# A ring of split tiles that grows from four to seven slots in every hop, and two chunks of hop 1 turned by blocks over DRAM

## The chip, the cores and the metric

The kernel runs on one core of a Trainium2 chip. The metric is the device time of one execution in microseconds. Before the change three executions gave 251.08, 250.04 and 250.26 us, a median of 250.26 us. The execution that the profiler recorded took 250.16 us, of which the span from the first to the last instruction is 248.4 us; the other 1.8 us lie around the span.

## The reference

Two graph layers on 2048 nodes with 128 features each, with a dense 2048 x 2048 matrix `A`:

```
h = relu(A @ (x @ W1) + b1);  h = relu(A @ (h @ W2) + b2);  x = layernorm(x + h)
f = (A @ x @ V1 + A @ A @ x @ V2 + A @ A @ A @ x @ V3) / 3;  out = layernorm(x + f)
```

`W1`, `W2`, `V1`, `V2`, `V3` are 128 x 128. Everything is float32.

## The kernel before

`A` is multiplied with 2048 x 128 operands five times: five **hops**, 0 to 4. The transposed matrix is loaded once, in hop 0, and stays in SBUF. A hop makes 4 **chunks** of 512 output columns, each as 16 **tiles** (k = 0 to 15): a tile is 128 rows of the transposed matrix by 512 columns, 256 KB. To keep float32 accuracy, each tile and each operand is split into a high part (the value rounded to fp32r) and a low part (the rest), and a tile costs TensorE three matmuls of 512 columns: `high x low`, `high x high`, `low x high` (`tile_products`, lines 519, 520, 529). The 64 tiles of hop 0 are numbered below in the order of their loads, so chunk 0 has tiles 0 to 15 and chunk 1 tiles 16 to 31.

**The ring.** One tile in four keeps its split in SBUF from hop 0 on (resident). The other twelve of a chunk are split anew in each hop: ScalarE (ACT) copies the tile to a slot of `ring_high` (line 722), VectorE (DVE) subtracts to make `ring_low` (line 854), TensorE uses both. Such a tile is an **item**; items are numbered through the program, 0 to 246 (a few of them are sums rather than tiles, "wide" items). The ring has 4 slots, so ACT can be at most 4 items ahead of TensorE: it waits until TensorE has used the item that held the slot before. In hop 4 alone, from the eighth tile on, three blocks of the operand that nobody reads any more are slots as well, 7 in all (`DEEP_FROM`, `used_before`, `slot_of`).

**What sets the order.** Each engine runs its own instructions in program order. TensorE runs a list of steps (`STEPS`: tiles in `tile_order`, with the wide items put in). Other work of ACT and DVE is placed between items: `visits(n)` runs ahead of item n. The place is reckoned by `room_after`: the first item whose slot is free only once TensorE has passed a given point. With a ring of 4 that is 4 items further than TensorE's point, with 7 it is 7 items further. So the work stands, by the ring's rules, as soon after TensorE's point as ACT could get there if it is always a full ring ahead.

**After a chunk** its sum in PSUM is copied by ACT to `chunk_t` (`evacuate`, visited at `room_after` of the chunk's end; in hop 0 the copy adds the bias and the relu). Then it must be transposed or multiplied:

- `post` on TensorE, 4 steps after the chunk's last tile: in hops 0 and 3 four 128 x 128 matmuls with `W2` or `V3` (line 494), else four transposes (line 496). It waits for ACT's copy (`chunk_evacuated`). TensorE's later steps stand behind it.
- or, for the chunks in `BY_BLOCKS`, without TensorE: DVE turns 32 x 32 blocks (line 751), SyncE stores them to DRAM (`store_blocks`, line 391) and loads them back in four strips (`load_rows`, line 402), and after the number of steps that the table gives, ACT or DVE picks the result up.

The result becomes the next hop's operand: `operand_tiles` splits it (ACT line 666, DVE line 803), in hops 1 and 4 after the residual (line 765) and the normalisation. In hop 0 ACT splits at the same visit as the post.

**Loads.** SyncE issues the tiles of hop 0 in order, waiting for the tile sixteen before it (line 379), and `W2` with the biases ahead of tile 20. ACT's copy of a tile in hop 0 waits for that tile's own semaphore: `adj_in1_6` is chunk 1's seventh streamed tile, k = 8, so tile 24.

**Start.** TensorE runs 7 throw-away matmuls (`warm`, line 558) on `chunk_t`, which DVE clears first (line 835), and then the products x @ W1 as their parts land (line 465).

## Time and profile before

| what | value |
|---|---|
| median of three executions | 250.26 us |
| the profiled execution | 250.16 us |
| its span | 248.4 us |
| TensorE busy | 242.4 us (98% of the span) |
| VectorE busy | 202.2 us (81%) |
| ScalarE busy | 191.6 us (77%) |
| DMA | 25.28 MB, nearly all of hop 0's loads in the first 52 us |

How to read it: PE is TensorE's matmuls and PEld its weight loads, which run beside them. ACT is ScalarE, DVE VectorE, POOL GpSimd, SP SyncE. Matmuls are pipelined, so the recorded lengths of successive matmuls overlap; the pace is read from their starts. A name such as L519 is line 519 of the kernel. An engine's idle time in square brackets at the end of a row is the time that it had nothing to do before that instruction, and what released it.

### The profile page before, as it was taken

What the parts mean: (1) busy time and instruction counts of PE and PEld (TensorE: products, weight loads), DVE (VectorE), ACT (ScalarE), POOL (GpSimd) and SP (SyncE); (2) the same over time, 40 slices, a digit from 0 to 9 for tenths busy, and PEclk for the clock granted to TensorE, in tenths of its full rate; (3) what the DMA queues carried; (4) which work ended last, traced back from release to release, by engine and by line L of the source; (5) the groups of instructions that cost most, each with busy time, mean ns of one, the idle gap of its engine ahead of it and who ended that gap; (6) DMA issues with size and microseconds to landing.
All of it is one profiled execution on the core that took longest, in us unless ns stands there. A gap on an engine that the chain in (4) does not pass through costs nothing.

```text
span 248.4 us, 3724 instructions
## 1 busy us (share of the span) xinstructions
PE 242.4 (98%) x1118; PEld 202.1 (81%) x1118; DVE 202.2 (81%) x385; ACT 191.6 (77%) x337; POOL 15.9 (6%) x25
## 2 busy tenths in 40 slices
PE   8999999999999999999999999999999999999992
PEld 8888888888888888888888888888888888888881
DVE  0797999796878989897897878786886879888945
ACT  2898998887769878879778777867677798678752
POOL 1000000000003030311000000000000000011322
PEclk9999999999999999999999999999999999999998
DMA  7999999940000000000033121200340300304012
GB/s 234 362 396 383 386 387 387 393 184 0 0 3 1 1 0 3 0 0 0 1 112 63 43 42 54 33 0 1 72 90 11 84 0 3 78 16 119 0 47 82
DMA packets 31556, 25.28 MB, mean 102 GB/s; under 512 B 20400, under 2 KB 21296, under 8 KB 31408
## 3 DMA queue, kind: packets, MB, share of 16 engines
q1 hardware_dynamic: 31248, 24.72, 30.6%
q10 hardware_dynamic: 288, 0.33, 0.4%
q8 instruction: 9, 0.15, 0.3%
q14 instruction: 11, 0.09, 0.1%
HBM read 21.63 MB, written 3.41 MB: 101 GB/s over the span
## 4 chain that ended last, share of the span: by engine, by line
PE 97%; DVE 1%; POOL 0%; issue 0%; DVEq 0%; POOLq 0%
PE filters L519 19%; PE filters L520 19%; PE filters L529 19%; PE pair L519 10%; PE pair L529 10%; PE pair L520 10%; PE weighted L494 2%; PE filters L558 1%; PE pair L465 1%; PE turned L496 1%; PE turned L465 0%; PE weighted L465 0%; PE filters L554 0%; PE weighted L548 0%; PE weighted L542 0%; PE weighted L543 0%
## 5 line engine op out<-in xcount | busy, mean ns | idle before, releaser
L854 DVE TENSOR_TENSOR ring_low<-adj,ring_high 128x512 fp32r<-128x512 f32 x221 | 146.3, 686 | 27.1 <-ACT ring_high L722 25.4
L722 ACT ACTIVATE ring_high<-adj 128x512 fp32r<-128x512 f32 x221 | 136.1, 629 | 29.4 <-PE filters L520 10.8
L519 PE MATMUL filters<-ring_high,operand_low 128*128 128x512 f32 x137 | 54.5, 398 | 0.0
L529 PE MATMUL filters<-ring_low,operand_high 128*128 128x512 f32 x137 | 53.5, 390 | 0.0
L520 PE MATMUL filters<-ring_high,operand_high 128*128 128x512 f32 x137 | 53.3, 389 | 0.0
L519 PE MATMUL pair<-ring_high,operand_low 128*128 128x512 f32 x84 | 32.8, 391 | 0.0
L529 PE MATMUL pair<-ring_low,operand_high 128*128 128x512 f32 x84 | 32.7, 390 | 0.0
L520 PE MATMUL pair<-ring_high,operand_high 128*128 128x512 f32 x84 | 32.7, 389 | 0.0
L529 PEld LDWEIGHTS filters<-ring_low,operand_high 128*128 128x128 f32 x137 | 25.7, 188 | 5.6 <-DVE ring_low L854 0.2
L520 PEld LDWEIGHTS filters<-ring_high,operand_high 128*128 128x128 f32 x137 | 25.8, 188 | 5.3 <-issue 0.2
L519 PEld LDWEIGHTS filters<-ring_high,operand_low 128*128 128x128 f32 x137 | 25.7, 188 | 5.3 <-issue 0.2
L446 POOL TENSOR_TENSOR rstd<-moments,exponent 128x2 f32<-128x2 f32 x14 | 13.7, 978 | 224.8 <-DVE moments L782 224.8
L681 ACT ACTIVATE nodes<-nodes,shift,rstd 128x128 f32<-128x128 f32 x30 | 14.2, 487 | 8.5 <-DVE shift L793 8.4
L519 PE MATMUL filters<-resident_high,operand_low 128*128 128x512 f32 x48 | 18.7, 390 | 0.0
L529 PE MATMUL filters<-resident_low,operand_high 128*128 128x512 f32 x48 | 18.7, 390 | 0.0
L529 PEld LDWEIGHTS pair<-ring_low,operand_high 128*128 128x128 f32 x84 | 15.8, 188 | 3.6 <-DVE ring_low L854 0.3
L520 PE MATMUL filters<-resident_high,operand_high 128*128 128x512 f32 x48 | 18.7, 389 | 0.0
L520 PEld LDWEIGHTS pair<-ring_high,operand_high 128*128 128x128 f32 x84 | 15.8, 188 | 3.3
L519 PEld LDWEIGHTS pair<-ring_high,operand_low 128*128 128x128 f32 x84 | 15.8, 188 | 3.2
L854 DVE TENSOR_TENSOR operand_low<-adj,operand_high 128x512 fp32r<-128x512 f32 x18 | 11.9, 682 | 1.5 <-ACT operand_high L722 1.0
L722 ACT ACTIVATE operand_high<-adj 128x512 fp32r<-128x512 f32 x18 | 10.9, 625 | 1.0 <-PE filters L520 0.7
L859 DVE TENSOR_TENSOR resident_low<-resident_raw,resident_high 128x512 fp32r<-128x512 f32 x16 | 11.0, 685 | 0.0
(112 smaller groups left out, 265.7 us busy)
## 6 DMA issues: line engine op xcount, KB each, us to landing
adj<-a_t SPq DMA_DIRECT2D x48, 256.0 KB, 9.6
resident_raw<-a_t SPq DMA_DIRECT2D x16, 256.0 KB, 9.8
scratch<-turned_blocks SPq DMA_DIRECT2D x9, 256.0 KB, 2.0
turned_rows<-scratch SPq DMA_DIRECT2D x36, 64.0 KB, 2.7
nodes<-x_rows SPq DMA_DIRECT2D x1, 1024.0 KB, 11.8
lead<-lead_in SPq DMA_DIRECT2D x3, 256.0 KB, 3.4
out_rows<-nodes SPq DMA_DIRECT2D x3, 256.0 KB, 2.5
lead<-lead_in ACTq DMA_DIRECT2D x1, 192.0 KB, 3.0
```

The lines of the kernel that those rows point to most:

```text
L446: nc.gpsimd.tensor_tensor(rstd[:, part], moments[:, part, 1], exponent[:, part], ALU.pow).then_inc(rstd_ready, 1)
L465: done = nc.tensor.matmul(product_of(g)[:, t - first, :], lead[:, 1 + t, :], lead[:, 0, :], start=True, stop=True)
L494: last = nc.tensor.matmul(weighted[:, t, :], tile, par[:, w:w + D], start=True, stop=True)
L496: last = nc.tensor.transpose(turned[:, t, :], tile, ident[:])
L519: nc.tensor.matmul(bank, y_low, a_high, start=first, stop=False)
L520: used = nc.tensor.matmul(bank, y_high, a_high, start=False, stop=False)
L529: used = nc.tensor.matmul(bank, y_high, a_low, start=False, stop=last)
L558: nc.tensor.matmul(filters[:, 1, 0:P], chunk_t[:, 0:P], chunk_t[:, 0:P], start=True, stop=True)
L681: nc.scalar.activation(tile, tile, ACT.Identity, bias=shift[:, t:t + 1], scale=rstd[:, t:t + 1]).then_inc(normalised, 1)
L722: nc.scalar.activation(high_slot(n), source, ACT.Copy).then_inc(high_ready, 1)
L854: nc.vector.tensor_tensor(low_slot(n), source, high_slot(n).bitcast(F32), ALU.subtract).then_inc(low_ready, 1)
L859: nc.vector.tensor_tensor(resident_low[:, c, j, :], resident_raw[:, c, j, :], resident_high[:, c, j, :].bitcast(F32), ALU.subtract).then_i ...
```

## The change

1. **The ring grows in each hop.** `spare_places` offers, in every hop, the blocks of chunks 1 to 3 of the operand that the hop will fill, from the hop's ninth tile until the end of the chunk that will fill the block. `ring_places` gives each item the free place that was used longest ago. In hop 0 the depth is 4 for items 0 to 8, then 5 and 6, 7 for items 11 to 28, 6 for items 29 to 34, 5 for 35 to 49, and 4 again; the later hops follow the same pattern. `room_after` searches the same table.
2. **Chunks 0 and 1 of hop 1 go by blocks** (14 and 13 steps after the chunk), so TensorE loses two posts of hop 1; DVE gains two block turns and SyncE two stores and eight loads.
3. **Hop 0 splits later**: `splits` with `SPLIT_LATER` moves ACT's and DVE's split of chunks 0, 1 and 2 by 14, 4 and 2 items; odd chunks of hop 0 get the PSUM bank `turned` (`weighted_bank`), and `bank_free` asks for the split two chunks back.
4. Smaller edits: chunk 1 of hop 1 is normalised by the plan `LATE`; three wide items of hop 2 stand elsewhere; the small tiles are placed first and everything from `adj` on starts at a multiple of 2048 bytes (before: 1152 bytes behind one); `par` holds `W2` and later `V3`, loaded once hop 0's posts are over, and the biases are a tile and a transfer of their own; the throw-away matmuls read a constant zero, so DVE clears nothing.

What this does to the visits of `evacuate` in hop 0, with TensorE's post unmoved:

| chunk of hop 0 | ACT's copy stands ahead of item, before | after | last tile that ACT copies ahead of it, after |
|---|---|---|---|
| 0 | 15 | 18 | 24 |
| 1 | 27 | 29 | 39 |
| 2 | 39 | 40 | 53 |
| 3 | 51 | 51 | 63 |

```diff
-BY_BLOCKS = {(2, 0): 17, (2, 1): 18, (2, 2): 16, (2, 3): 17, (3, 0): 20, (3, 1): 20, (3, 2): 19, (4, 0): 14, (4, 1): 13}
+BY_BLOCKS = {(1, 0): 14, (1, 1): 13, (2, 0): 17, (2, 1): 18, (2, 2): 16, (2, 3): 17, (3, 0): 20, (3, 1): 20, (3, 2): 19, (4, 0): 14, (4, 1): 13}
+LATE_CHUNKS = (1, 3,)
+SPLIT_LATER = {(0, 0): 14, (0, 1): 4, (0, 2): 2}
-WIDE_AFTER = {(2, 0): 9, (2, 1): 11, (3, 0): 4}
+WIDE_AFTER = {(2, 0): 10, (2, 1): 11, (2, 2): 8, (3, 0): 4}
...
+SPARE_FROM = 8
...
+def spare_places():
+    opened, closed = {}, {}
+    for hop in range(HOPS):
+        for c in range(1, CHUNKS):
+            opened[hop, c] = BEFORE[STEPS.index(tile_order(hop)[SPARE_FROM])] - 1
+            closed[hop, c] = BEFORE[end_of(hop, c)] if hop < HOPS - 1 else ITEMS
+    return opened, closed
+
+def ring_places():
+    free, closed = spare_places()
+    free.update({slot: slot - RING for slot in range(RING)})
+    places, before = [], []
+    for n in range(ITEMS + OVERHANG + 3 * RING):
+        place = min((p for p in free if n < closed.get(p, n + 1)), key=free.get)
+        places.append(place)
+        before.append(free[place])
+        free[place] = n
+    return places, before
...
 def room_after(items):
-    return next(n for n in range(items + RING, items + RING + SPARE_SLOTS + 1) if used_before(n) >= items)
+    return next(n for n, before in enumerate(USED_BEFORE) if before >= items)
...
+def splits(n, later):
+    return [(hop, c) for hop in (0, 2, 3) for c in range(CHUNKS)
+            if room_after(BEFORE[post_step(hop, c)]) + SPLIT_LATER.get((hop, c), 0) + later == n]
...
+        place[0] = (place[0] + BANK - 1) // BANK * BANK
         adj = sb("adj", [P, CHUNKS, BLOCKS, CHUNK])
...
+        def weighted_bank(hop, c):
+            return turned if hop == 0 and c % 2 else weighted
...
-                    sp.dma_start(par[:, W2:V3], params[:, W2:V3]).then_inc(layer_0_in, 16)
+                    sp.dma_start(par[:], params[:, W2:V3]).then_inc(layer_0_in, 16)
+                    sp.dma_start(bias[:], params[:, BIASES:]).then_inc(layer_0_in, 16)
...
+            for c in range(2):
+                store_blocks(1, c)
+                load_rows(1, c)
             store_blocks(2, 0)
...
-                elif hop == 0 and c > 0:
-                    pe.wait_ge(operand_low_ready, operands(hop, c - 1))
+                elif hop == 0 and c > 1:
+                    pe.wait_ge(operand_low_ready, operands(hop, c - 2))
...
-                nc.tensor.matmul(filters[:, 1, 0:P], chunk_t[:, 0:P], chunk_t[:, 0:P], start=True, stop=True)
+                nc.tensor.matmul(filters[:, 1, 0:P], zeros, zeros, start=True, stop=True)
...
-                for hop, c in posts(n, 0):
-                    if hop in (0, 2, 3):
-                        operand_tiles(hop, c)
+                for hop, c in splits(n, 0):
+                    operand_tiles(hop, c)
...
                     if n >= RING:
-                        act.wait_ge(high_used, used_before(n) + 1)
-                        act.wait_ge(low_ready, used_before(n) + 1)
+                        act.wait_ge(high_used, USED_BEFORE[n] + 1)
+                        act.wait_ge(low_ready, USED_BEFORE[n] + 1)
...
-            nc.vector.memset(chunk_t[:, 0:P], 0.0).then_inc(warm_ready, 1)
```

Three places in the order of the instructions, before and after. The first is ACT's queue in hop 0, from the copies of chunk 1's first tiles on, with the semaphores that each instruction waits for (`adj_in1_6` is tile 24's, `resident_in1_1` tile 23's). Before:

```order
L722 ACTIVATE ring_high<-adj 128x512 [waits adj_in1_2,low_ready,high_used]
L726 ACTIVATE resident_high<-resident_raw 128x512 [waits resident_in1_0]
L722 ACTIVATE ring_high<-adj 128x512 [waits adj_in1_3,low_ready,high_used]
L647 ACTIVATE chunk_t<-filters,par 128x512 [waits layer_0_in,chunk_summed]
L722 ACTIVATE ring_high<-adj 128x512 [waits adj_in1_4,low_ready,high_used]
L722 ACTIVATE ring_high<-adj 128x512 [waits adj_in1_5,low_ready,high_used]
L726 ACTIVATE resident_high<-resident_raw 128x512 [waits resident_in1_1]
L722 ACTIVATE ring_high<-adj 128x512 [waits adj_in1_6,low_ready,high_used]
```

The same place in ACT's queue after the change:

```order
L756 ACTIVATE ring_high<-adj 128x512 [waits adj_in1_2,low_ready,high_used]
L760 ACTIVATE resident_high<-resident_raw 128x512 [waits resident_in1_0]
L756 ACTIVATE ring_high<-adj 128x512 [waits adj_in1_3,low_ready,high_used]
L756 ACTIVATE operand_high<-adj 128x512 [waits adj_in1_4,low_ready,high_used]
L756 ACTIVATE operand_high<-adj 128x512 [waits adj_in1_5,low_ready,high_used]
L760 ACTIVATE resident_high<-resident_raw 128x512 [waits resident_in1_1]
L756 ACTIVATE operand_high<-adj 128x512 [waits adj_in1_6,low_ready,high_used]
L682 ACTIVATE chunk_t<-filters,bias 128x512 [waits layer_0_in,chunk_summed]
```

The copy of chunk 0's sum to `chunk_t` moved behind four more copies of tiles, the last of them tile 24's.

The second place is TensorE's queue in hop 1, around the fourth step after chunk 0. Before:

```order
L529 MATMUL filters<-ring_low,operand_high 128x512
L519 MATMUL filters<-resident_high,operand_low 128x512
L520 MATMUL filters<-resident_high,operand_high 128x512
L529 MATMUL filters<-resident_low,operand_high 128x512
L496 MATMUL turned<-ident,chunk_t 128x128 x4
L519 MATMUL filters<-ring_high,operand_low 128x512
L520 MATMUL filters<-ring_high,operand_high 128x512
```

After:

```order
L565 MATMUL filters<-ring_low,operand_high 128x512
L555 MATMUL filters<-resident_high,operand_low 128x512
L556 MATMUL filters<-resident_high,operand_high 128x512
L565 MATMUL filters<-resident_low,operand_high 128x512
L555 MATMUL filters<-ring_high,operand_low 128x512
L556 MATMUL filters<-ring_high,operand_high 128x512
```

The four transposes are gone here, and once more a chunk later; nothing else of TensorE's queue moved.

The third place is ACT's queue in hop 3, where chunk 0's product is copied to `chunk_t` (`chunk_t<-weighted`) and the sum of chunk 1 is copied as a wide item (`<-pair`). Before:

```order
L722 ACTIVATE ring_high<-pair 128x512
L722 ACTIVATE ring_high<-adj 128x512 x4
L650 ACTIVATE chunk_t<-weighted 128x512
L722 ACTIVATE ring_high<-pair 128x512
L722 ACTIVATE ring_high<-adj 128x512 x4
L650 ACTIVATE chunk_t<-weighted 128x512
```

After:

```order
L756 ACTIVATE operand_high<-pair 128x512
L756 ACTIVATE operand_high<-adj 128x512
L756 ACTIVATE ring_high<-adj 128x512 x3
L756 ACTIVATE ring_high<-pair 128x512
L756 ACTIVATE operand_high<-adj 128x512
L685 ACTIVATE chunk_t<-weighted 128x512
L756 ACTIVATE operand_high<-adj 128x512
L756 ACTIVATE ring_high<-adj 128x512 x4
L685 ACTIVATE chunk_t<-weighted 128x512
```

The first copy to `chunk_t` moved two items back and now stands behind the wide item of chunk 1 and one tile.

## Rows read from the trace of the kernel before

**Rows 1.** The page, busy time of the engines:

```profile
PE 242.4 (98%) x1118; PEld 202.1 (81%) x1118; DVE 202.2 (81%) x385; ACT 191.6 (77%) x337; POOL 15.9 (6%) x25
```

**Rows 2.** The page, the chain that ended last, shares by engine:

```profile
PE 97%; DVE 1%; POOL 0%; issue 0%; DVEq 0%; POOLq 0%
```

**Rows 3.** Waits of TensorE's matmuls: total us, times, longest:

```profile
PE filters L558 <- DVE chunk_t L835: 1.1, 1, 1.1
```

**Rows 4.** Timeline of TensorE in hop 0: start us, us, instruction:

```profile
12.13 0.39 PE L519 MATMUL filters<-ring_high,operand_low 128*128 128x512 f32 x1
...
22.79 0.39 PE L529 MATMUL filters<-resident_low,operand_high 128*128 128x512 f32 x1
23.02 1.05 PE L494 MATMUL weighted<-par,chunk_t 128*128 128x128 f32 x8
```

**Rows 5.** Timeline of ACT in hop 0, in brackets the idle time:

```profile
21.61 0.67 ACT L647 ACTIVATE chunk_t<-filters,par 128x512 f32<-128x512 f32 x1
...
23.47 0.63 ACT L722 ACTIVATE ring_high<-adj 128x512 fp32r<-128x512 f32 x1 [0.67 <-DMA adj<-a_t]
24.00 0.62 ACT L726 ACTIVATE resident_high<-resident_raw 128x512 fp32r<-128x512 f32 x1
24.74 0.64 ACT L722 ACTIVATE ring_high<-adj 128x512 fp32r<-128x512 f32 x1
```

**Rows 6.** DMA from 14 to 27 us, and SyncE's issue of tiles 24 to 26:

```profile
DMA packets 2862, 5.03 MB, mean 387 GB/s; under 512 B 318, under 2 KB 446, under 8 KB 2861
...
adj<-a_t SPq DMA_DIRECT2D x17, 256.0 KB, 9.9
...
15.37 1.38 SPq L370 DMA_DIRECT2D adj<-a_t  x3
```

**Rows 7.** Timeline of ACT and TensorE at the last chunk's first half:

```profile
241.16 0.57 ACT L733 ACTIVATE chunk_t<-filters 128x512 f32<-128x512 f32 x1
...
241.79 0.44 PE L615 MATMUL weighted<-ident,chunk_t 128*128 128x128 f32 x2
```

**Rows 8.** Timeline of TensorE in hop 1, first matmul behind each post:

```profile
70.62 0.48 PE L519 MATMUL filters<-ring_high,operand_low 128*128 128x512 f32 x1
...
81.95 0.47 PE L519 MATMUL filters<-ring_high,operand_low 128*128 128x512 f32 x1
```

**Rows 9.** Timeline of TensorE at the start:

```profile
1.05 3.36 PE L558 MATMUL filters<-chunk_t 128*128 128x128 f32 x14 [1.05 <-DVE chunk_t L835]
4.20 3.37 PE L465 MATMUL pair<-lead 128*128 128x128 f32 x16
```

**Rows 10.** Stretches: us, busy us by engine, TensorE's granted clock, DMA share, GB/s:

```profile
10.00:20.00 10.00, 10.00 (x45) 8.23 (x44) 10.00 (x18) 9.59 (x17) 0.00 (x0) 1.00 1.05 389
...
58.60:105.00 46.40, 46.40 (x219) 38.57 (x218) 39.05 (x85) 36.73 (x67) 6.39 (x6) 1.00 0.00 1
...
246.10:248.40 2.30, 0.00 (x0) 0.00 (x0) 0.00 (x0) 0.00 (x0) 0.00 (x0) 0.50 0.34 114
```

**Rows 11.** Timeline of DVE and ACT in hop 3, chunks 1 and 2 by blocks:

```profile
178.58 0.70 DVE L751 STREAM_TRANSPOSE turned_blocks<-chunk_t 128x512 f32<-128x512 f32 x1
...
187.55 0.63 ACT L666 ACTIVATE operand_high<-turned_rows 128x512 fp32r<-128x512 f32 x1 [1.60 <-DMA turned_rows<-scratch]
...
191.82 0.70 DVE L751 STREAM_TRANSPOSE turned_blocks<-chunk_t 128x512 f32<-128x512 f32 x1
...
199.05 0.63 ACT L666 ACTIVATE operand_high<-turned_rows 128x512 fp32r<-128x512 f32 x1 [0.82 <-DMA turned_rows<-scratch]
```

**Rows 12.** Timeline of TensorE at the end, its last matmuls:

```profile
243.07 0.43 PE L577 MATMUL turned<-ident,rest_t 128*128 128x128 f32 x2
```

**Rows 13.** TensorE's groups by line, half tiles: columns 0 to 255, then 256 to 511:

```profile
L569 PE MATMUL filters<-resident_high,operand_high 128*128 128x256 f32 x4 | 1.1, 283 | 0.0
...
L569 PE MATMUL pair<-resident_high,operand_high 128*128 128x256 f32 x4 | 1.1, 282 | 0.0
```

More of the change, by code:

```diff
@@ L125, with first_spare @@
 ITEMS = BEFORE[-1]
-DEEP_FROM = BEFORE[STEPS.index((SPARE, 0, 8))] + RING
-def used_before(n):
-    if n < DEEP_FROM:
-        return n - RING
-    return max(n - RING - SPARE_SLOTS, DEEP_FROM - RING - 1)
-def slot_of(n):
-    if n < DEEP_FROM:
-        return n % RING
-    turn = (n - DEEP_FROM) % (RING + SPARE_SLOTS)
-    return RING + turn if turn < SPARE_SLOTS else (DEEP_FROM + turn - SPARE_SLOTS) % RING
+OVERHANG = 12
+def spare_places():
[15 more added lines that the diff above has]
+    return places, before
+PLACES, USED_BEFORE = ring_places()
+def first_spare(n):
+    place = PLACES[n]
+    return place not in range(RING) and all(p in range(RING) or p[0] != place[0] for p in PLACES[:n])
 def room_after(items):
-    return next(n for n in range(items + RING, items + RING + SPARE_SLOTS + 1) if used_before(n) >= items)
+    return next(n for n, before in enumerate(USED_BEFORE) if before >= items)
 CLOSE = {"stats": (1, 3), "moments": (2, 4), "shift": (4, 6), "apply": (5, 6, 7, 8), "high": 9, "low": 10}
@@ L176, in norm_plan @@
 def norm_plan(hop, c):
-    return LATE if (hop, c) == (1, 3) else CLOSE if hop == HOPS - 1 else WIDELY
+    return LATE if hop == 1 and c in LATE_CHUNKS else CLOSE if hop == HOPS - 1 else WIDELY
 def norms(n, part, at=None):
@@ L294, in slot @@
         def slot(ring, operand, n):
-            if slot_of(n) < RING:
-                return ring[:, slot_of(n), :]
-            c = slot_of(n) - RING + 1
-            return operand[:, (SPARE + 1) % 2, c * TPC:(c + 1) * TPC, :].rearrange("p t d -> p (t d)")
+            if PLACES[n] in range(RING):
+                return ring[:, PLACES[n], :]
+            hop, c = PLACES[n]
+            return operand[:, (hop + 1) % 2, c * TPC:(c + 1) * TPC, :].rearrange("p t d -> p (t d)")
         def turned_place(tensor, hop, c):
@@ L492, in post @@
                     if hop in (0, 3):
-                        w = V3 if hop else W2
-                        last = nc.tensor.matmul(weighted[:, t, :], tile, par[:, w:w + D], start=True, stop=True)
+                        last = nc.tensor.matmul(weighted_bank(hop, c)[:, t, :], tile, par[:], start=True, stop=True)
                     else:
@@ L664, in operand_tiles @@
                     act.wait_ge(post_multiplied, visited(hop, c))
[L665 removed]
+                    source = turned[:] if hop == 2 else weighted_bank(hop, c)[:]
                 nc.scalar.activation(operand_high[:, (hop + 1) % 2, part, :], source, ACT.Copy
@@ L799, in operand_tiles @@
                 high, low = operand_high[:, (hop + 1) % 2, part, :], operand_low[:, (hop + 1) % 2, part, :]
-                source = {1: nodes[:, part, :], 2: turned[:]}.get(hop, weighted[:])
-                if (hop, c) in BY_BLOCKS:
+                source = {1: nodes[:, part, :], 2: turned[:]}.get(hop, weighted_bank(hop, c)[:])
+                if hop != 1 and (hop, c) in BY_BLOCKS:
                     source = turned_rows[:, (hop + 1) % 2, part, :]
@@ L818, in visits @@
                         residual(hop, c)
-                for hop, c in posts(n, 1):
-                    if hop in (0, 2, 3):
-                        operand_tiles(hop, c)
+                for hop, c in splits(n, 1):
+                    operand_tiles(hop, c)
                 for half in range(HALVES):
```

57 lines of the change are left out of this document (29 added, 28 removed).

## The prediction

> **What bounds the kernel now.** I read the page's busy times first: TensorE is busy 242.4 of 248.4 us and the two engines that feed it have a fifth and more of the span free [rows 1]. A busy TensorE need not be a bounding one, so I went on to the chain that ended last, which runs 97% over TensorE [rows 2], and to TensorE's waits: the list has one entry, 1.1 us at the very start [rows 3]. From then on TensorE never stands still for anyone long enough to be listed. The pace says the same: from the start at 12.13 us to that at 22.79 us are 47 steps from one 512-column matmul to the next, 226.8 ns each [rows 4], so a tile (three matmuls) takes 0.68 us, a chunk of 16 tiles 10.89 us. The reader is to see two things in this. Only what takes work off TensorE, or off its head and tail, can gain. And whatever makes it wait anywhere is lost in full, since nothing behind has slack to give back.
>
> **What the change takes off TensorE.** Two of hop 1's posts. The first matmuls behind two successive posts start at 70.62 and 81.95 us, 11.33 us apart [rows 8]; less 10.89 us for the tiles, a post of four transposes costs 0.44 us. Two are 0.89 us with rounding: **-0.89 us**. The head: the throw-away matmuls start at 1.05 us because DVE clears `chunk_t` first, and the products start at 4.20 us behind them [rows 9]. They can now start up to 1 us earlier. Yet from 10 to 20 us DVE is busy 10.00 of 10.00 us [rows 10], so the tiles that follow can hardly come sooner; and the next paragraph's wait ends at a time that TensorE's head start doesn't move. I cost the head at nothing.
>
> **The copy that moves behind a load.** TensorE reaches chunk 0's post of hop 0 at 23.02 us [rows 4]. It needs ACT's copy of the sum to `chunk_t`, which before ran from 21.61 us for 0.67 us, 0.7 us ahead of need [rows 5]. With seven places instead of four, `room_after` puts that copy ahead of item 18 instead of item 15, while the post stays where it was. In ACT's queue it now stands behind the copy of tile 24, which waits for tile 24 to land. That is the wrong assumption of a deeper ring here: ACT cannot be seven items ahead in hop 0, since the tiles are not there yet.
>
> When is tile 24 there? ACT waited 0.67 us for the DMA of tile 22, until 23.47 us [rows 5]. A tile of 256 KB at 387 GB/s takes 0.68 us [rows 6], so tile 24 is due 1.35 us later, at 24.8; the trace has its copy starting at 24.74 us, 0.74 us behind the one before, where ACT's own spacing is 0.53 us (23.47 to 24.00) [rows 5]. The load was issued at 15.37 us and takes 9.9 us in the median [rows 6], so issuing it is not what is late: the DMA engines are full (share 1.05 from 10 to 20 us [rows 10]), and none of the changes of TensorE's time moves it. From 24.74 us: 0.53 us of ACT's spacing, 0.67 us for the copy to `chunk_t`, 25.94 us; TensorE follows such a copy by 0.06 us (241.16 + 0.57 to 241.79) [rows 7]: 26.00 us instead of 23.02. **+2.98 us.** The biases' own transfer comes ahead of tile 20 and pushes the tiles: from nothing to about 0.2 us, the time of the 65 KB beside it at 387 GB/s; I take **+0.1 us**.
>
> The same move at chunks 1 and 2 costs nothing. Chunk 1's copy comes behind tile 39, due 15 tiles or 10.2 us after tile 24, so the copy ends near 36.8 us; TensorE's post, 11.8 us after the first one (10.89 and a post of 0.89), is at 37.8. That 1 us is there only because the first post was late. Chunk 2's copy stands behind tile 53, due near 44.5 us, and its post comes near 49.6.
>
> **The other edits.** The later splits of hop 0 are asked for two chunks on or in hop 1: free. The block route of hop 1: from the end of DVE's turn to ACT's pick-up, where ACT waited for the rows, 6.5 us (191.82 + 0.70 to 199.05) and, where two chunks share the queue, 8.3 us (178.58 + 0.70 to 187.55) [rows 11]. The turn ends about 3 us after the chunk (copy 0.67, a DVE item and the turn of 0.70, with their waits), and DVE asks after 14 tiles, 9.5 us, so the rows are at most 1.8 us late. Behind DVE's wait stand its next items, and TensorE waits for those only when DVE's lead is used up; at 0.9 us for an item (12 of 16 tiles) six items are 5.5 us. Free, and at the worst 1.8 us. DVE's load in hop 1: 39.05 of 46.40 us [rows 10], with two turns 40.5 of 45.5: room is left. In hop 3 the copy of chunk 0's product moves two items back, and with it the rows that ACT already waits 1.60 and 0.82 us for [rows 11]; ACT's pick-up of chunk 1 also moves one item on. I take nothing, with one item, 0.9 us, as the upper bound. Loading `V3` late is far from its use in hop 3.
>
> **The sum**, against the profiled execution: 250.16 + 2.98 + 0.1 - 0.89 = 252.35 us. The median of the runs is 0.1 us above that execution, less than the sum is good for: **252.4 us**. With the small terms' bounds: 252.2 to 253.5 for the likely ones, 255 if hop 1's rows cost their worst as well.
>
> **Rivals.**
>
> *TensorE's clock falls in the wait* (slower still). TensorE would stand idle for 2.9 us in the middle of its work. At the end of the trace its last matmul ends at 243.50 us [rows 12], and from 246.10 us the granted clock is 0.50, 1.2 in place of 2.4 GHz [rows 10]: that is 2.6 us later, less than this wait. At the start fourteen matmuls took 3.36 us, 0.24 us each [rows 9], where eight of the same size took 1.05 us at the post, 0.13 each [rows 4]: that is what the slow clock costs. It would last at most as long as at the start, where the pace was slow from 1.05 us until somewhere ahead of 7.6 us (4.20 + 3.37), and half of that time is lost: up to 3.3 us, at the least almost nothing; I take 1.6 us in the middle: 254.0 us. Against it: the row shows one fall, with nothing coming after, and not that an interruption always brings one. The Trainium skill, "TensorE: Matmul & The Clock Gate", section "Why this matters for your kernels", warns against idle gaps between bursts of matmuls in mid-kernel, because they bring the clock back to half its rate; by that rule the time is this rival's.
>
> *The streams get faster because the tiles lie at multiples of 2048 bytes* (not slower). The place is every 512-column matmul from the post on, some 220 us (23.02 to 243.07) [rows 4, 12]. One per cent off the 226.8 ns, 2.2 us, makes up for the sum and gives 250.2; two per cent give 248. What speaks for it: the change moves nearly every tile. Against it: of the half tiles of the last chunk, columns 0 to 255 lie across such a boundary and columns 256 to 511 do not (they begin 1152 and 2176 bytes behind one), and their matmuls took 283 and 282 ns [rows 13]. The Trainium skill, same page, section "Back-to-back issue gap", gives N / 2.4 + 2.5 ns, 216 ns for 512 columns; by that estimate 5% of the stream could be won, and the trace of before shows it nowhere.
>
> *The copy is not late* (faster): if tile 24 landed ahead of 21.6 us, or the engine ran the copy earlier than the queue has it, only the 0.89 us would remain and perhaps a part of the head: 249.2 us. The DMA rows leave no room for three microseconds.
>
> *More waits than I see*: hop 1's rows or hop 3's shift, at 0.9 us: 253.3 us.
>
> **How the numbers follow.** The forecast, 252.4 us: 0.52. The clock falls, 254.0: 0.30. More waits, 253.3: 0.06. The first copy is late by less than I reckon (tile 24 a microsecond earlier), 251.4: 0.04. The streams gain, 250.2 or less: 0.05. The copy isn't late, 249.2: 0.03. What a measurement can tell from no change is 0.5%, so faster is below 249.0 and slower above 251.5 us. Faster: the last case and a little of the one ahead of it, 0.04. Same: the rest of that one, and the case of 251.4 us, 0.08. Slower: 0.88. The forecast's own range is 252.0 to 253.0; the stated one takes in the clock's case, 251.2 to 254.7 us.
>
> **What would show it.** In the chain or the list of waits TensorE waits about 3 us at the first post (line 530 after the change) for ACT's `chunk_t`; ACT's timeline has the copy of tile 24 near 24.7 us and the copy to `chunk_t` right behind it; all of hop 1 starts some 3 us late; between the chunks of hop 1 TensorE's starts are 10.89 us apart; the granted clock stays at 1.00 behind 26 us, or shows a stretch of 0.50 there if the clock's rival holds. It is wrong if the first post starts ahead of 25 us, if a second wait above 0.5 us stands in the list, or if the pace of 226.8 ns changes.

## The result, and the profile after

Twenty executions of the changed kernel have a median of 251.22 us (250.64 to 255.58), twenty of the kernel before 250.14 us (249.72 to 251.08): a ratio of 1.0052 with a 95% interval of 1.0036 to 1.0069; the ratio leaves out the two longest executions, 255.10 and 255.58 us, as slow runs, and the medians are of all twenty. The change makes the kernel slower, by about as little as a measurement can tell from nothing: by the bound that the prediction set, 251.5 us, this median counts as "same", to which it gave 0.08. A second set, `after_again`, has a median of 250.89 us and a ratio of 1.0029 (1.0014 to 1.0044). The forecast was 252.4 us in a range of 251.2 to 254.7: the sign is right, and the predicted loss of 2.2 us is twice the measured 1.1. The first median lies 0.02 us inside the range's lower end and the second 0.3 us below it, so that the range was met is luck; the forecast's own range without the clock's case, 252.0 to 253.0, holds neither. Four of the first twenty executions lie at 253.9 to 255.6 us and none between 251.9 and those. The profiled execution, 253.86 us with a span of 252.0, is one of the four.

The page of that execution: busy times, and the chain that ended last by engine, where TensorE's share was 97% [rows 1, 2]:

```profile
PE 243.5 (97%) x1110; PEld 201.5 (80%) x1110; DVE 202.1 (80%) x386; ACT 188.8 (75%) x337; POOL 14.8 (6%) x25
...
PE 87%; SPq 5%; DMA 3%; issue 1%; DVE 1%; ACT 1%; POOL 0%; DVEq 0%; ACTq 0%; POOLq 0%
```

TensorE has eight matmuls fewer, and the chain now leaves it for SyncE's issues and the DMA of `adj`. Where it does so is in the list of TensorE's waits (total us, times, longest), which had one entry [rows 3]:

```profile
PE weighted L530 <- ACT chunk_t L682: 2.8, 1, 2.8
PE filters L594 <- PEq L940: 0.8, 1, 0.8
```

TensorE's timeline there (start us, us, instruction, idle before it in brackets); before, the post stood at 23.02 us right behind the product at 22.79 [rows 4]:

```profile
22.56 0.39 PE L565 MATMUL filters<-resident_low,operand_high 128*128 128x512 f32 x1
25.74 2.07 PE L530 MATMUL weighted<-par,chunk_t 128*128 128x128 f32 x8 [2.79 <-ACT chunk_t L682]
27.46 0.77 PE L555 MATMUL filters<-ring_high,operand_low 128*128 128x512 f32 x1
```

And ACT's, where the copy of tile 24 (24.48) and then that to `chunk_t` (25.01) follow a wait for a load [rows 5]:

```profile
23.24 0.63 ACT L756 ACTIVATE operand_high<-adj 128x512 fp32r<-128x512 f32 x1 [1.26 <-DMA adj<-a_t]
23.78 0.63 ACT L760 ACTIVATE resident_high<-resident_raw 128x512 fp32r<-128x512 f32 x1
24.48 0.63 ACT L756 ACTIVATE operand_high<-adj 128x512 fp32r<-128x512 f32 x1
25.01 0.67 ACT L682 ACTIVATE chunk_t<-filters,bias 128x512 f32<-128x512 f32 x1
```

In the same rows the post takes 2.07 us instead of 1.05 and the first product 0.77 instead of 0.48. The stretches say why (us, busy us of each engine with instruction counts, then TensorE's granted clock, DMA share, GB/s):

```profile
25.00:25.72 0.72, 0.00 (x0) 0.00 (x0) 0.72 (x2) 0.72 (x3) 0.00 (x0) 1.00 1.07 410
25.72:29.14 3.42, 3.40 (x12) 3.12 (x13) 2.68 (x5) 2.48 (x5) 0.00 (x0) 0.50 1.05 403
29.14:33.00 3.86, 3.86 (x18) 3.18 (x18) 3.12 (x5) 3.09 (x7) 0.00 (x0) 1.00 1.06 407
```

For 3.42 us behind the wait the clock is at 1.2 instead of 2.4 GHz. From the post's start to that of the fifth product behind it are 3.50 us, where `after_again` needs 1.92: 1.6 us are lost. So this execution adds up: 250.16 before, + 2.72 for the post at 25.74 instead of 23.02, - 0.89 for two posts, + 1.6 for the clock, + 0.46 for two small waits in hop 2 that are shown further down, = 254.0 against 253.86 us. It is not the usual case, though: in `after_again`'s profiled execution of the same kernel (251.43 us) the wait is 1.6 us and the clock stays up.

```profile
PE weighted L530 <- ACT chunk_t L682: 1.6, 1, 1.6
```

The copy of tile 24 and then the post in that execution:

```profile
23.60 0.63 ACT L756 ACTIVATE operand_high<-adj 128x512 fp32r<-128x512 f32 x1 [0.15 <-DMA adj<-a_t]
```

```profile
24.86 1.16 PE L530 MATMUL weighted<-par,chunk_t 128*128 128x128 f32 x8 [1.58 <-ACT chunk_t L682]
```

A last row that the forecast did not have is the DMA rate of hop 0. From 30 to 38 us, the kernel before and then the one after:

```profile
30.00:38.00 8.00, 8.00 (x41) 6.78 (x40) 7.68 (x14) 7.45 (x15) 0.00 (x0) 1.00 1.05 387
```

```profile
30.00:38.00 8.00, 8.00 (x37) 6.62 (x36) 6.57 (x11) 6.72 (x13) 0.00 (x0) 1.00 1.05 404
```

The engines are as full as before (1.05) and move 4.4% more.

### The profile page after: what moved, and what is told of

Same layout as the page of the kernel before. It is cut to its first block, busy times and chain, and to the rows that moved or that the text cites. A ratio compares the mean times of both kernels' runs of the same rounds, so it can differ in the third digit from the quotient of the medians.

```text
span 252.0 us, 3729 instructions
## 1 busy us (share of the span) xinstructions
PE 243.5 (97%) x1110; PEld 201.5 (80%) x1110; DVE 202.1 (80%) x386; ACT 188.8 (75%) x337; POOL 14.8 (6%) x25
## 4 chain that ended last, share of the span: by engine, by line
PE 87%; SPq 5%; DMA 3%; issue 1%; DVE 1%; ACT 1%; POOL 0%; DVEq 0%; ACTq 0%; POOLq 0%
PE filters L555 17%; PE filters L556 17%; PE filters L565 17%; PE pair L565 10%; PE pair L555 10%; PE pair L556 10%; DMA adj<-a_t 3%; SPq L400 3%; PE weighted L530 2%; SPq L398 1%; PE turned L530 1%; SPq L404 1%; PE turned L532 1%; POOL rstd L487 0%; PE weighted L584 0%
## 5 line engine op out<-in xcount | busy, mean ns | idle before, releaser
L888 DVE TENSOR_TENSOR ring_low<-adj,ring_high 128x512 fp32r<-128x512 f32 x165 | 109.0, 685 | 20.2 <-ACT ring_high L756 18.6
L756 ACT ACTIVATE ring_high<-adj 128x512 fp32r<-128x512 f32 x165 | 100.2, 626 | 22.2 <-PE filters L556 10.8
L888 DVE TENSOR_TENSOR operand_low<-adj,operand_high 128x512 fp32r<-128x512 f32 x74 | 49.1, 684 | 9.4 <-ACT operand_high L756 7.7
L756 ACT ACTIVATE operand_high<-adj 128x512 fp32r<-128x512 f32 x74 | 44.9, 626 | 8.3 <-PE filters L556 5.5
L555 PE MATMUL filters<-ring_high,operand_low 128*128 128x512 f32 x103 | 41.1, 399 | 0.0
L565 PE MATMUL filters<-ring_low,operand_high 128*128 128x512 f32 x103 | 40.7, 395 | 0.1
L556 PE MATMUL filters<-ring_high,operand_high 128*128 128x512 f32 x103 | 40.4, 392 | 0.0
L555 PE MATMUL filters<-operand_high,operand_low 128*128 128x512 f32 x52 | 20.4, 391 | 0.0
L565 PE MATMUL filters<-operand_low,operand_high 128*128 128x512 f32 x52 | 20.2, 389 | 0.0
L556 PE MATMUL filters<-operand_high 128*128 128x512 f32 x52 | 20.2, 389 | 0.0
```

The costliest lines, as they stand in the source:

```text
L555: nc.tensor.matmul(bank, y_low, a_high, start=first, stop=False)
L556: used = nc.tensor.matmul(bank, y_high, a_high, start=False, stop=False)
L565: used = nc.tensor.matmul(bank, y_high, a_low, start=False, stop=last)
L756: nc.scalar.activation(high_slot(n), source, ACT.Copy).then_inc(high_ready, 1)
L888: nc.vector.tensor_tensor(low_slot(n), source, high_slot(n).bitcast(F32), ALU.subtract).then_inc(low_ready, 1)
```

## The experiments

The theory was that one thing makes the change slow, ACT's copy of chunk 0's sum behind tile 24, against rivals that other parts of the change cost the time. Runs of the kernel before beside these had medians of 250.08 to 250.17 us.

### The changed kernel again

No edit.

> The changed kernel as it is, to see how its runs scatter and what an execution looks like whose clock does not fall. Theory (the late copy is the whole loss): every run's TensorE waits once, at the first post of hop 0, 1.5 to 2.9 us, and its time is the time of before - 0.9 + (first post's start - 23.0); runs in which the granted clock falls behind that wait are 1.7 us slower or more; median 251.2, fall in about a quarter of the runs. Rival (something spread over the program, as the deeper ring or the added DMAs, costs a part): the wait at the first post accounts for less than two thirds of the excess, and more waits stand in the list.

Measured: 250.89 us (250.53 to 252.15, ten executions), no execution above 252.15. The post starts at 24.86 us. So over both sets four of thirty executions are the long ones, and without them the change costs about 0.8 to 1.0 us.

### The copy of hop 0's sums back where it was

In the changed kernel, `copy_early` places hop 0's copies four items behind the chunk, as before, and leaves the rest of the change; `copy_early_first` does so for chunk 0 alone (its condition is `(hop, c) == (0, 0)`).

```diff
-            if ... and room_after(BEFORE[evacuation_step(hop, c)]) == n]
+            if ... and copy_item(hop, c) == n]
+def copy_item(hop, c):
+    done = BEFORE[evacuation_step(hop, c)]
+    return done + RING if hop == 0 else room_after(done)
```

> The changed kernel with ACT's copies of hop 0's sums back at four items behind the chunk's end (ahead of items 15, 27 and 39), all else as changed. Theory: the wait at the first post is gone, nothing takes its place, time 250.14 - 0.9 = 249.25 us, perhaps 0.2 less for the head (first post at 22.8 in place of 23.0); no run above 250.5. Rival (the loss is spread): above 250.0, with waits elsewhere.

> The same for chunk 0 alone; the copies of chunks 1 and 2 stay ahead of items 29 and 40. Theory: chunk 1's post, which the late first post had sheltered, now waits 0.3 to 1.2 us for ACT's copy behind tile 39; time 249.6 to 250.4 us, between copy_early and the changed kernel. Rival (the second copy would have been in time anyway): the same as copy_early, no wait at the second post.

Measured: `copy_early` 249.05 us (248.89 to 249.55, six executions), ratio 0.9953 (0.9935 to 0.9971). It beats both kernels. TensorE no longer waits at a post; the first one starts at 22.54 us, with the copy done at 21.61:

```profile
22.54 1.05 PE L536 MATMUL weighted<-par,chunk_t 128*128 128x128 f32 x8
```

```profile
20.94 0.67 ACT L688 ACTIVATE chunk_t<-filters,bias 128x512 f32<-128x512 f32 x1
```

The place of these copies alone is worth 250.89 - 249.05 = 1.8 us, more than the whole loss; the rest of the change is a gain of 1.05 us. `copy_early_first` takes 249.74 us (249.30 to 250.01, ten executions), 0.7 us more. A likely reason is that the other copies come late too, as the prediction had it, once the first one does not. Its profile does not show that wait: in that execution TensorE came to the first post late, at 23.19 us, after small waits for DVE in hop 0. The copy of chunk 1's sum ends there at 34.77 us and the post follows at 34.97; in `copy_early` that post starts at 34.33, before such a copy would be done.

### The late copy alone, in the kernel before

```diff
+    return {(0, 0): 18, (0, 1): 29, (0, 2): 40}.get((hop, c), room_after(done))
```

> The kernel before, ring of four and all, with only ACT's copies of hop 0's sums put ahead of items 18, 29 and 40. Theory: the first post starts at 25.5 to 26.0 in the slow case and near 25 in the quick one in place of 23.0; time 250.14 + 2 to 3 = 252.1 to 253.1 us, and runs with a clock fall 1.7 us above. Rival (the deeper ring's traffic or placing does it): 250.1 to 250.8 us.

Measured: 252.51, 252.92, 255.76 and 256.03 us. The profile is of the first:

```profile
PE weighted L500 <- ACT chunk_t L653: 2.4, 2, 2.2
```

```profile
24.80 1.16 PE L500 MATMUL weighted<-par,chunk_t 128*128 128x128 f32 x8 [2.16 <-ACT chunk_t L653]
```

The first post starts at 24.80 us, 1.8 us later than before [rows 4], and chunk 1's, whose copy now comes 0.2 us late as well, 2.2 us later: nearly all of the 2.35 us between the two profiled executions. Moving the visits is enough to make the loss, without a deeper ring. The two long executions, at mean clocks of 0.990 and 0.989 against 0.998 and 0.997, are 3.2 us longer still.

### Work put into the wait

In `before_copy_late`, TensorE runs ten throw-away products on zeros ahead of its first wait:

```diff
+                if (hop, c) == (0, 0):
+                    for _ in range(10):
+                        nc.tensor.matmul(pair[:, 0, 0:P], zeros, zeros, start=True, stop=True)
```

> before_copy_late (the kernel before, with the copies of hop 0's sums moved to where the change puts them), with ten throw-away products of 128 columns on TensorE ahead of the first post, about 2.2 us, so that TensorE works through the wait for ACT's copy; their result is overwritten and used by nothing. Theory (the wait costs its own 2.2 us, and in some executions 1.6 to 3.2 us more because TensorE's clock halves for a while behind an idle stretch of that length): 252.3 to 253.0 us in every execution, none above 254, and no granted clock of 0.50 in the stretch behind the first post; the same wait as before, filled, saves nothing of its own. Rival (the long executions of before_copy_late, 255.8 and 256.0 us, have another cause): two of four executions again lie about 3 us above the others.

Measured: 253.27 to 254.22 us in five executions, median 253.43, so none of them 3 us above the others. The wait is gone from the timeline and the clock stays at 1.00:

```profile
23.19 2.39 PE L498 MATMUL pair<-const-float32-0.0 128*128 128x128 f32 x20
25.53 1.16 PE L505 MATMUL weighted<-par,chunk_t 128*128 128x128 f32 x8
```

```profile
26.00:30.00 4.00, 4.00 (x23) 3.38 (x22) 2.06 (x4) 2.86 (x6) 0.00 (x0) 1.00 1.06 388
```

The price was 0.4 us above what I expected: the post is 2.51 us later than before, and chunk 1's post waits another 0.23. The products are not what delays it: tile 24 landed at 24.16 us here and at 23.43 in `before_copy_late`, and the post follows that landing by 1.37 us in both. One execution in five is above the 254 us that I had set as the limit. No long execution in five, against two of four without the products, fits the theory that the idle stretch brings the clock down; for so few they are no proof by themselves. The rows of the profile after and of `spare_4` below, where the fall begins as the wait ends, are the stronger evidence.

### The place of `adj`, three times

The line that moves `adj` to a multiple of 2048 bytes left out of the changed kernel (`after_unaligned`), out of `copy_early` (`early_unaligned`), and put into the kernel before with what makes room for it, among this the biases' own transfer and a later load of `V3` (`before_aligned`). Without the line the tiles begin 1984 bytes behind a multiple of 2048, because the small tiles stand ahead of them; in the kernel before it is 1152 bytes.

```diff
-        place[0] = (place[0] + BANK - 1) // BANK * BANK
```

> The kernel after the change, with the one line left out that moves adj to a multiple of 2048 bytes; nothing else differs. Theory (the place of adj is what made the loads faster): from 30 to 38 us the loads move about 387 GB/s as in the kernel before, not 404 as in the one after; tile 24 lands some 0.5 us later than in the runs with 404 GB/s, the wait at the first post grows by as much, and the time is 251.3 to 251.8 us against 250.9 for the change. Rival (the faster loads come from the order of the work, or from the biases' own transfer): 404 GB/s stays, and with it 250.9 us. A rival on the other side, that the place of the tiles matters to TensorE as well: the pace leaves 226.8 ns for each 512-column matmul; at 1 per cent the time would move by 2.2 us.

> copy_early without the line that moves adj to a multiple of 2048 bytes. Theory (the place of adj gives the loads 404 instead of 386 GB/s, and TensorE, which follows DVE from 10 to 20 us and DVE the loads, reaches the first post up to 0.5 us sooner with it): 386 GB/s, the first post near 23.0 us instead of 22.54, and 249.3 to 249.6 us instead of 249.05. Rival (the loads' rate reaches the time only through the late copy, which copy_early doesn't have; the head start comes from chunk_t being cleared no longer by the engine that feeds TensorE): 386 GB/s, but 249.0 to 249.2 us.

> The kernel before, with the small tensors placed ahead of adj and adj moved to a multiple of 2048 bytes as in the change (to have room for it, the biases get a transfer of their own and V3 is loaded into W2's place behind hop 0, as in the change); the order of the work, the ring of four and the copies of the sums stay. Theory (the place of adj alone gives the faster loads): 404 instead of 387 GB/s from 30 to 38 us. Of the time: if TensorE's start hangs on the loads, the first post comes at 22.5 to 22.8 us instead of 23.02 and the time is 249.6 to 249.9 us; if it hangs on DVE, which is busy from 10 to 20 us without a gap, 250.1 us as before, within 0.2. A rival on the other side: W2's transfer and the biases' stand ahead of tile 20 and push it, and the time is 250.3 us or more.

Measured: the loads move 386 GB/s without the line and 404 with it. In stretches from 30 to 38 us, `after_unaligned` and then `before_aligned`:

```profile
30.00:38.00 8.00, 8.00 (x42) 6.75 (x40) 7.52 (x12) 7.55 (x14) 0.00 (x0) 1.00 1.05 386
```

```profile
30.00:38.00 8.00, 8.00 (x41) 6.78 (x40) 7.38 (x13) 7.53 (x15) 0.00 (x0) 1.00 1.05 404
```

`after_unaligned` took 251.70 us in the profiled execution, with a wait of 2.2 us at the post, as expected; the other three took 253.4 to 253.5 at a mean clock of 0.993, so its median, 253.42, missed the expected 251.3 to 251.8. What TensorE waited in those three is not recorded. `before_aligned` has a median of 249.58 us (249.33 to 250.38, twelve executions), ratio 0.9981 (0.9972 to 0.9991): the place of the tiles, with what makes room for it, gains 0.56 us. Its first post starts at 22.46 us. `early_unaligned`, 249.41 us (248.89 to 249.91, eleven executions), lies where its theory had it, 0.36 us above `copy_early`, but its first post starts at 22.73 us, earlier than expected, and the intervals of the two ratios overlap (0.9953 to 0.9984 and 0.9935 to 0.9971): this pair alone would settle nothing.

### The posts, and the ring

`early_posts` is `copy_early` with chunks 0 and 1 of hop 1 turned by TensorE's posts; `ring_four` is `copy_early` with the ring growing in hop 4 alone; `spare_4` is `copy_early` with the ring growing from a hop's tile 4.

```diff
-BY_BLOCKS = {(1, 0): 14, (1, 1): 13, (2, 0): 17, ...}
+BY_BLOCKS = {(2, 0): 17, ...}
...
-    for hop in range(HOPS):
+    for hop in (HOPS - 1,):
...
-SPARE_FROM = 8
+SPARE_FROM = 4
```

> copy_early with chunks 0 and 1 of hop 1 turned by TensorE's posts again, and their rows not sent over DRAM. Theory (two posts are 0.89 us of TensorE's time, and the small waits for DVE's low part at the start of hop 2, 0.46 us together, come with the block route of these chunks): 249.05 + 0.89 - 0.46 = 249.5 us if the waits go with it, 249.95 us if they stay; the distance between the starts behind two successive posts of hop 1 is 11.33 us again instead of 10.89. Rival (the two posts are hidden, and what copy_early gained is the head and the loads): 249.0 us.

> copy_early, but the ring grows into blocks still to be filled in hop 4 alone, as it did in the kernel before; hops 0 to 3 have four places. Theory (nothing waits for a place in the ring in hops 0 to 3, TensorE's list of waits being empty there): 249.05 us, within 0.3, and TensorE's waits at the start of hop 2 between 0.2 and 0.9 us. Rival (the deeper ring is what carries TensorE over hop 1's and hop 3's block turns): TensorE waits for ring_low or for the turned rows in hops 1 to 3, 0.9 us or more each, and the time is 250 us or more.

> copy_early with the ring growing from a hop's tile 4 on instead of tile 8, in every hop. Theory (the small waits for DVE's low part at the start of hop 2, 0.46 us together, come from a ring of four places there, since with four places in all of hops 0 to 3 they were 1.4 us): they become 0.1 to 0.3 us, and the time 248.6 to 248.9 us. Rival (they come from the norms of three chunks that the block route packs into the last chunk of hop 1, and DVE has no time left there whatever the ring): they stay, 249.05 us. A rival on the other side: what stands in the ring's queue further ahead of the norms delays these, and TensorE waits for hop 2's operands: 249.5 us or more.

Measured: `early_posts` 249.69 us (249.41 to 250.05, eleven executions). The first products behind its two posts stand at 69.90 and 81.23 us, 11.33 us apart as in [rows 8], and there is no wait at the start of hop 2. In `copy_early` two small ones stand there, each with its row of DVE's low part late. Successive starts are 0.23 us apart where nothing is late; here 0.36 and then, behind it, 0.34:

```profile
101.70 0.39 PE L562 MATMUL pair<-ring_high,operand_high 128*128 128x512 f32 x1
102.06 0.50 PE L571 MATMUL pair<-ring_low,operand_high 128*128 128x512 f32 x1
102.40 0.39 PE L561 MATMUL pair<-resident_high,operand_low 128*128 128x512 f32 x1
```

With the second one, from 116.09 us, that is 0.46 us. So of the 0.89 us that the two posts cost, about half comes back as these waits; between the medians the block route of hop 1 is worth 0.64 us.

`ring_four`: 250.41 us (249.86 to 250.81, eleven executions), 1.4 us above `copy_early`, which the rival had and the theory had not. The same two places wait longer, as in this row, and a third one joins, 1.4 us together instead of 0.46, though none of them has the 0.9 us that the rival named:

```profile
102.78 0.50 PE L571 MATMUL pair<-ring_low,operand_high 128*128 128x512 f32 x1 [0.36 <-DVE ring_low L894]
```

So the deeper ring carries TensorE over most of what is late at the start of hop 2. I took from this that a ring that grows earlier would remove the rest. `spare_4` says no: 254.17 us (252.71 to 254.51, five executions). The third expectation held there, the one on the other side. What is placed by `room_after` moves back with the ring, here the split of hop 1's last chunk for hop 2 by three items (ahead of item 116 instead of 113), and TensorE waits for it:

```profile
121.37 0.77 PE L561 MATMUL pair<-ring_high,operand_low 128*128 128x512 f32 x1 [2.11 <-DVE operand_low L843]
```

The clock falls again, as the stretches show:

```profile
114.00:118.80 4.80, 4.80 (x23) 3.98 (x22) 4.10 (x11) 4.28 (x10) 1.05 (x1) 1.00 0.01 2
118.80:121.30 2.50, 0.46 (x3) 0.04 (x1) 1.97 (x4) 2.50 (x6) 0.00 (x0) 1.00 0.00 0
121.30:124.60 3.30, 3.23 (x8) 2.55 (x9) 3.03 (x6) 1.96 (x4) 0.00 (x0) 0.52 0.00 0
```

### The post moved instead of the copy

```diff
-SPLIT_LATER = {(0, 0): 14, (0, 1): 4, (0, 2): 2}
+SPLIT_LATER = {(0, 0): 9, (0, 1): 4, (0, 2): 2}
...
-    return end_of(hop, c) + POSTS_AFTER.get((hop, c), 4)
+    return end_of(hop, c) + POSTS_AFTER.get((hop, c), 9 if (hop, c) == (0, 0) else 4)
```

> The kernel after the change, with TensorE's first post of hop 0 nine steps behind its chunk instead of four, and DVE's and ACT's split of its result asked for five steps sooner in turn, so that it stays where it was; the copy stays behind the copy of tile 24. Theory (the wait is only a matter of where the post stands, and the copy is needed 5 x 0.68 = 3.4 us later, more than the 1.6 to 2.8 us of the wait): no wait at the first post, which starts near 26 us without one; chunk 1's post then comes on time at 34.3 us and waits 0.3 to 0.6 us for its own copy, as in copy_early_first; 249.3 to 249.8 us, no execution with a clock of 0.50 in the stretch. Rival (ACT's copy reads the bank that the products behind it need, so that a later post only moves the wait to them): 250.5 us or more.

Measured: 249.62 us (249.42 to 250.29, eleven executions), ratio 0.9983 (0.9970 to 0.9995). The first post runs at 25.83 us without a wait, and chunk 1's waits for its copy:

```profile
PE turned L530 <- ACT chunk_t L682: 0.4, 1, 0.4
```

This is the wait that the prediction had named and `copy_early_first` could not show. The median of `post_later` is as good as that run's (249.74) and worse than that of moving all the copies (249.05).

## Why the prediction was right and where it was off

**The mechanism held.** The first post waits for ACT's copy, the copy stands behind that of tile 24, and tile 24 behind its load. Moving the copies back removes the loss (`copy_early`), and moving them in the old kernel makes it (`before_copy_late`). The steps behind the landing are exact: in the trace's landings the last part of tile 24 is there at 24.37, 23.49, 23.82, 23.43 and 24.16 us in `after`, `after_again`, `after_unaligned`, `before_copy_late` and `late_filled`, and the post starts 1.36 or 1.37 us later in each. The prediction's own steps, from that landing in the kernel before (24.63) to 26.00, are 1.37 us too.

**The step that failed is the size of that term, +2.98 us.** As the prediction reckons it, by the post's start against 23.02 us, it was 2.72 us in the profile after and 1.84 us in `after_again`, where the post at 24.86 us is ahead of the 25 us that the prediction named as a sign of being wrong. Between the medians the late copies cost 1.8 us (`after_again` against `copy_early`). The step took tile 24's landing from one execution and said that nothing in the change moves it. Both were wrong.

- The change moves it: with `adj` at a multiple of 2048 bytes the loads are 4.4% faster, and the middle one of tile 24's sixteen parts lands at 22.47 to 22.89 us in the nine traces with aligned tiles and at 23.05 to 23.46 in the five others. In the kernel before the late copies cost 2.4 and 2.8 us in the two shorter executions. The prediction had the alignment in a rival, but only for TensorE's streams. The Trainium skill, "DMA: Bandwidth & Descriptors", section "How a descriptor splits into AXI transactions", says that a descriptor which starts off a multiple of 256 bytes spends beats on bytes that it does not use. By that rule a row of 2048 bytes that begins 1152 bytes behind a multiple of 2048, so 128 behind one of 256, takes 68 beats instead of 64; an estimate of 6% from that page of the Trainium skill. The trace agrees in sign and shows 4.4%. By the same rule a row that begins 1984 bytes behind, so 192 behind a multiple of 256, takes 70 beats, an estimate of 9% from the same section of the Trainium skill, but those kernels load at the same 386 GB/s. The Trainium skill tells the rule of the reading end, while here the written end is moved; that it is the cause is not shown.
- It differs between executions. In the trace's landings of the kernel before, the last of the sixteen DMA engines brings its part of tile 24 at 24.63 us and the fifteenth at 23.62; in the profiled execution after, 24.37 and 23.21; in `after_again` 23.49 and 23.21. One straggling engine was a microsecond of the term. In each of these traces a 16 KB instruction packet of about 1 us runs in hop 0, at 21.14 and 21.04 us in the first two and at 23.22 in the third, too late for tile 24. In thirteen of the fourteen traces the last part falls 0.4 to 1.6 us further behind the fifteenth, and stays there, with the first or second tile whose middle part lands after that packet starts, and not before. With the packet at 22.47 us that is tile 24 in `copy_early` and tile 25 in `post_later`. In `copy_early_first` the last part is 0.6 us behind all along and catches up. That the packet makes the straggler fits this, but no run moved the packet, so the cause is not shown.

**Head at nothing: too little, by the medians.** The prediction left nothing here because DVE is busy for all of 10 to 20 us [rows 10]. `before_aligned` gains 0.56 us, and the earlier start of the products, 3.90 instead of 4.20 us, is not needed for it: this kernel still waits 1.1 us for DVE's clearing. That the gain lies ahead of the first post is likely but not shown. Its post comes at 22.46 instead of 23.02 us, but in this pair of executions the products x @ W1 differ already, 2.29 us where [rows 9] have 3.37:

```profile
4.20 2.29 PE L469 MATMUL pair<-lead 128*128 128x128 f32 x16
```

The granted clock rises to 1.00 at 4.89 us there and at 7.16 us in the kernel before. From one execution to the next this varies: over eight traces with aligned tiles TensorE has done the steps ahead of the first post at 22.39 to 23.33 us, over the five others at 22.48 to 23.19, and one trace of each kernel does not tell them apart.

**Two posts, -0.89 us: right in size, but not free.** The posts are gone, and 11.33 us between chunks come back with them in `early_posts`. The prediction costed the block route of hop 1 at nothing up to 1.8 us, for rows that come late. They do not: DVE adds them at 77.80 and 88.00 us in `copy_early`, without a wait for DMA. What is late is DVE's low part of two tiles at the start of hop 2, 0.46 us. `early_posts` shows that this goes with the block route, which moves the normalisation of three chunks to the end of hop 1; that the normalisation is what delays DVE is argued, not tried. It was not in the list of costs, though it lies inside the bounds.

**The small terms.** `before_aligned` has the biases' own transfer as well and is faster in spite of it; the 0.1 us is not seen. For chunk 1's copy the prediction's terms give an end at 36.1 us (25.94 + 10.2), not 36.8; the copy ends at 35.15 us in `after_again` and 37.41 in the profile after, ahead of the post in both, so the cost of nothing held in the changed kernel. In the kernel before the same move cost 0.2 us at that post (`before_copy_late`). In hop 3 of the profile after, ACT waits for its rows in two places, as before [rows 11], and TensorE for none:

```profile
L701 ACT ACTIVATE operand_high<-turned_rows 128x512 fp32r<-128x512 f32 x5 | 3.1, 625 | 1.7 <-DMA turned_rows<-scratch 1.7
```

Before, two waits of 1.60 and 0.82 us stood there: no loss, as taken.

**Put together:** 250.14 before, - 0.56 for the place of the tiles, - 0.89 + 0.46 for hop 1's posts, + 1.84 for the late copies, makes 250.99 us; the two medians of the changed kernel are 251.22 and 250.89. The terms come from different runs, and with the 0.64 us between medians for hop 1's posts it is 250.8. Against the forecast of 252.4 us, 1.1 us is the late copy, 0.6 the place of the tiles, and 0.5 the other way is DVE in hop 2.

**The rivals.** The clock's fall is real, at the place that the rival gave in the one long execution that was profiled. The three other long ones of the thirty have mean clocks of 0.987 to 0.991, where the rest have 0.994 and more. Two of the four are near the rival's 254.0 us (253.9 and 254.3) and two above it (255.1 and 255.6). As the likeliest outcome for the median it did not come, and at 0.30 its chance was about twice what the share of executions bears out. The Trainium skill's warning about idle gaps in mid-kernel ("TensorE: Matmul & The Clock Gate", "Why this matters for your kernels") is borne out by the falls in the profiles after and of `spare_4`. The length of the wait alone does not tell here whether a fall comes: waits of 1.6, 2.2 and 2.2 us passed without one (`after_again`, `before_copy_late`, `after_unaligned`), while 2.1 us in `spare_4` and 2.8 us in the profile after were followed by one. The streams did not gain from the alignment: in the profile after, ten steps from 72.10 to 74.37 us are 227 ns each, as before. The 216 ns that the prediction set beside them is, in the section of the Trainium skill that it names, the gap of an isolated matmul, so its 5% was no estimate for a stream. "The copy not late" is out. The case of "late by less than I reckon (tile 24 a microsecond earlier), 251.4" had 0.04 and is what the median did.

```profile
72.10 0.39 PE L556 MATMUL filters<-ring_high,operand_high 128*128 128x512 f32 x1
...
74.37 0.39 PE L565 MATMUL filters<-resident_low,operand_high 128*128 128x512 f32 x1
```

## What to carry to other kernels

When a rule places work "as soon as the ring allows", a deeper ring moves everything that the rule places, and the first thing to look at is what now stands behind something that is not there yet: here the copies of hop 0's sums, above all one copy behind one load, cost 1.8 us, and the cure is to place them by themselves. A landing time read from one execution is a sample; take it from several, or give the term the spread of the last DMA engine. When a change also moves a buffer's address, look at the loads' rate before you hold their landing fixed.

## What the hardware showed beyond what I expected

- Tiles of 128 rows of 2048 bytes load at 403 or 404 GB/s where the rows begin at multiples of 2048 bytes (nine traces of eight kernels), at 387 where they begin 1152 bytes behind one (three kernels) and at 386 where they begin 1984 bytes behind one (two kernels), from 30 to 38 us, with the DMA engines equally full (1.05 or 1.06) in all.
- In both profiles with a fall the clock falls as the wait ends. In the profile after it stays at 0.50 for 3.42 us, which costs 1.6 us. A wait of 2.1 us was followed by a fall and two of 2.2 us were not. The changed kernel has executions of two lengths, 250.5 to 252.2 and 253.9 to 255.6 us.
- One part in sixteen of a tile can land up to 1.6 us behind the others with the DMA engines full, and in thirteen of fourteen traces this begins with a 16 KB instruction packet beside the loads.
